# Routing part of the rows early on VectorE, in a fused quantized-linear and mixture-of-experts kernel

### Which function is being tuned?

```python
def _smooth_quant_linear(x, w):
    s = sqrt(max(amax_x, EPS) / max(amax_w, EPS))      # by column: the smooth scale
    xs, ws = x / s, w * s
    ...                                                # scales by row, rounding to int8 range
    return x_q @ w_q.T * x_scale * w_scale.T

def _expert_forward(xe, guw, dw):                      # one batch; two linears, 512 and 256 deep
    gate, up = split(_smooth_quant_linear(xe, guw), 2)
    return _smooth_quant_linear(silu(gate) * up, dw)

x = x + tanh(g_xattn) * vmap(_expert_forward)(layernorm(x), fside, ctx)
xn = layernorm(x)
scores = einsum('btd,ed->bte', xn, Wg)                 # 8 experts
topk_s, topk_i = top_k(scores, 2); probs = softmax(topk_s)
for e in range(8):
    h = silu(xn @ W1[e].T) * (xn @ W2[e].T)            # 352 wide
    y = y + w[..., e:e + 1] * (h @ W3[e].T)            # w: probs at the chosen experts
x = x + tanh(g_ffn) * y
```

### Which lines change?

- The top-2 choice of the first three batches (12 of the 16 row groups) runs in round 4, together with constants; their positions and their slot one-hots run in round 5, where `split_low(2)` stood. Only the last batch's four groups are routed after the rounds.
- `split_low(2)` runs after the row indices, at the head of the weights' arithmetic.
- The slot one-hots are multiplied by row numbers where they are made, one small instruction of VectorE for each row group and choice, in place of a product of the tile one-hot with row numbers; the probabilities are divided by the row numbers, times 2048, to make up for it.
- The counting matmuls are parted in the same way (`first_prefix`, `last_prefix`).
- In round 0 the first smooth scale precedes the second weight maximum.

```diff
+            def route_top(lo, hi):
+                n = hi - lo
+                pref_b = over_rows(pref[:, :], n)
+                for k in range(TOPK):
+                    src, tmp, oh = (scores if k == 0 else sc2)[:, lo:hi, :], tmp_e[:, lo:hi, :], ohs[:, lo:hi, k, :]
+                    step(v.tensor_reduce(top[:, lo:hi, k], src, X, ALU.max))
+                    step(v.tensor_tensor(tmp, src, over_e(top[:, lo:hi, k], n), ALU.is_equal))
+                    step(v.tensor_tensor(tmp, tmp, pref_b, ALU.mult))
+                    step(v.tensor_reduce(pick[:, lo:hi, k], tmp, X, ALU.max))
+                    step(v.tensor_tensor(oh, pref_b, over_e(pick[:, lo:hi, k], n), ALU.is_equal))
+                    if k == 0:
+                        step(v.scalar_tensor_tensor(out=sc2[:, lo:hi, :], in0=oh, scalar=-BIG, in1=src, op0=ALU.mult, op1=ALU.add))
...
+            def route_slots(lo, hi, prefix):
+                for k in range(TOPK):
+                    step(v.tensor_tensor(tmp_e[:, lo:hi, :], ohs[:, lo:hi, k, :],
+                                         prefix[:, :].rearrange("p (i e) -> p i e", e=E), ALU.mult))
+                    step(v.tensor_reduce(pos[:, lo:hi, k], tmp_e[:, lo:hi, :], X, ALU.add))
...
+            def fill_slots(lo, hi):
+                for i in range(lo, hi):
+                    for k in range(TOPK):
+                        last = v.tensor_scalar(row_slot[:, i * TOPK + k, :], iota_h[:, :], slot_of[:, i, k:k + 1],
+                                               row_id[:, i:i + 1], ALU.is_equal, ALU.mult)
+                return last
...
+            def route_first_rows():
+                wait(v, "r_shift_s", B)
+                v.wait_ge(s["prefix"], 1)
+                route_slots(0, FIRST, pA[1][:, 0:FIRST * E])
+                v.wait_ge(s["init_s"], 16)
+                fill_slots(0, FIRST).then_inc(s["slots_s"], 1)
...
                 first_ratio(r)
+                if r == 0:
+                    first_smooth(0)
                 second_weight_max(r)
                 if r == B + 1:
-                    wait(v, "r_shift_s", B)
-                    split_low(2)
+                    route_first_rows()
                 second_scores(r - 2)
-                first_smooth(r)
+                if r == B:
+                    route_constants()
+                    v.wait_ge(s["score_s"], B - 1)
+                    route_top(0, FIRST)
+                if r > 0:
+                    first_smooth(r)
...
-            v.tensor_tensor(row_entry, in_tile, row_b, ALU.mult)
-            iota_pb = iota_p[:, :].rearrange("p (a m) -> p a m", a=1).to_broadcast([P, NTOK, P])
-            v.wait_ge(s["init_s"], 16)
-            for k in range(TOPK):
-                slot_b = slot_of[:, k, :].rearrange("p (j a) -> p j a", a=1).to_broadcast([P, NTOK, P])
-                v.tensor_tensor(in_slot[:, k * NTOK:(k + 1) * NTOK, :], iota_pb, slot_b, ALU.is_equal
-                                ).then_inc(s["table_free"], 1)
+            v.tensor_tensor(in_tile, iota_tb, over_j(tile_of[:, :, :], J, NT), ALU.is_equal).then_inc(s["in_tile_s"], 1)
+            fill_slots(FIRST, NTOK).then_inc(s["late_slots_s"], 1)
...
             v.wait_ge(s["exp_s"], 1)
+            split_low(2)
             step(v.tensor_scalar(den, ex, 1.0, None, ALU.add))
```

More of the change, by code:

```diff
@@ L45 @@
 LOW_BEFORE = {1: 4, 3: 5, 4: 6, 6: 7}
-GAP_STEP = 6 * TOPK
+FIRST = (B - 1) * T
+TOP_STEPS = 6 * TOPK
+SLOT_STEPS = 2 * TOPK + 3
+GAP_STEP = 3 + 2 * TOP_STEPS + SLOT_STEPS
 EPS_LN = 1e-5
@@ L52 @@
 WSCALE = 256.0
+SHARE = 2048.0
 BIG = 3.0e38
@@ L101, in build_program @@
         gate_in = first_space[:, n:n + 2 * I].rearrange("p (a i) -> p a i", a=2)
-        second_space = sb("second_space", [P, WE - WU], F32)
+        second_space = sb("second_space", [P, KI * S + I], F32)
         n = KI * S // 2
@@ L135, in build_program @@
         pref = small("pref", E)
-        ohs = a_flat[:, 0:TOPK * ne].rearrange("p (k i e) -> p k i e", k=TOPK, e=E)
-        tmp_e, sc2, pos_e = (a_flat[:, (TOPK + i) * ne:(TOPK + i + 1) * ne].rearrange("p (i e) -> p i e", e=E) for i in range(3))
-        late_t = a_flat[:, (TOPK + 3) * ne:(TOPK + 3) * ne + NT * E].rearrange("p (t e) -> p t e", e=E)
+        r_flat = xqT[:, :, :].rearrange("p k m -> p (k m)").bitcast(F32)
+        ohs = r_flat[:, 0:TOPK * ne].rearrange("p (i k e) -> p i k e", k=TOPK, e=E)
+        tmp_e = r_flat[:, TOPK * ne:2 * TOPK * ne].rearrange("p (j e) -> p j e", e=E)
+        sc2 = r_flat[:, 2 * TOPK * ne:(2 * TOPK + 1) * ne].rearrange("p (i e) -> p i e", e=E)
+        late_t = r_flat[:, (2 * TOPK + 1) * ne:(2 * TOPK + 1) * ne + NT * E].rearrange("p (t e) -> p t e", e=E)
         h_flat = first_space[:, WU:]
         def pair(i):
-            return h_flat[:, i * TOPK * NTOK:(i + 1) * TOPK * NTOK].rearrange("p (k i) -> p k i", k=TOPK)
+            return h_flat[:, i * TOPK * NTOK:(i + 1) * TOPK * NTOK].rearrange("p (i k) -> p i k", k=TOPK)
         top, pick, prob, pos, tile_of, slot_of, tile_x = (pair(i) for i in range(7))
-        gap, ex, den = pair(7)[:, 0, :], pair(7)[:, 1, :], pair(8)[:, 0, :]
+        gap, ex, den = (h_flat[:, at:at + NTOK] for at in range(7 * TOPK * NTOK, 7 * TOPK * NTOK + 3 * NTOK, NTOK))
         row_no, prob_lo = pair(9), pair(10)
@@ L151, in build_program @@
         unf = h_flat[:, at + 4 * NT:at + 5 * NT]
+        at += 5 * NT
+        start_of = h_flat[:, at:at + TOPK * NTOK]
+        at += TOPK * NTOK
+        J, J1 = TOPK * NTOK, TOPK * FIRST
+        row_share = h_flat[:, at:at + TOPK * NTOK].rearrange("p (i k) -> p i k", k=TOPK)
         used = sb("used", [P, NTOK + 1, E], BF16)
@@ L155, in build_program @@
         n_tiles, n_ends, n_starts, ones_e = small("n_tiles", E), small("n_ends", E), small("n_starts", E), small("ones_e", E)
-        p_hi = sb("p_hi", [P, TOPK, NTOK], F16)
+        p_hi = sb("p_hi", [P, NTOK, TOPK], F16)
         iota_p = small("iota_p", P)
+        iota_h = sb("iota_h", [P, P], F16)
         iota_t = small("iota_t", NT)
@@ L165, in build_program @@
         zeros = x_in[:, 0, :]
-        in_slot = x_in[:, :, :].rearrange("p t d -> p (t d)").bitcast(F16)[:, 0:TOPK * NTOK * P].rearrange("p (j m) -> p j m", m=P)
-        row_entry = xn[:, :, :].rearrange("p t d -> p (t d)").bitcast(F16)[:, 0:TOPK * NTOK * NT].rearrange(
-            "p (j t) -> p j t", t=NT)
+        row_slot = x_in[:, :, :].rearrange("p t d -> p (t d)").bitcast(F16)[:, 0:TOPK * NTOK * P].rearrange("p (j m) -> p j m", m=P)
         prob_entry = second_space[:, :].bitcast(F16)[:, 0:TOPK * NTOK * 2 * NT].rearrange("p (j v t) -> p j v t", v=2, t=NT)
@@ L212, in build_program @@
             wl0 wl1 wl0_late wl1_late whi_s wlo_s
-            rt exp_s used_s prefix table idx_s te_s table_free
+            rt exp_s used_s prefix row_no_s slots_s in_tile_s late_slots_s prob_entry_s table idx_s te_s
             h_pad_s ix_s gather0 gather1 gather2 pXt x_hi_s x_lo_s up gate_s_s h_ready pTt h_hi_s h_lo_s down y_ready add0 add1 add2 init_s"""
@@ L678, in second_scores, with step, over_e, over_rows @@
                               pY[0][:, 0:T * E].rearrange("p (t e) -> p t e", t=T)).then_inc(s["score_s"], 1)
+            n_rt = [0]
+            def step(instruction):
+                n_rt[0] += 1
+                instruction.then_inc(s["rt"], 1)
+                v.wait_ge(s["rt"], n_rt[0])
+            def over_e(ap, n):
+                return ap.rearrange("p (i a) -> p i a", a=1).to_broadcast([P, n, E])
+            def over_rows(ap, n):
+                return ap.rearrange("p (a e) -> p a e", a=1).to_broadcast([P, n, E])
@@ new lines, in over_j @@
+            def over_j(ap, n, m):
+                return ap.rearrange("p i k -> p (i k)").rearrange("p (j a) -> p j a", a=1).to_broadcast([P, n, m])
+            def route_top(lo, hi):
[10 more added lines that the diff above has]
+                        step(v.scalar_tensor_tensor(out=sc2[:, lo:hi, :], in0=oh, scalar=-BIG, in1=src, op0=ALU.mult, op1=ALU.add))
+                v.tensor_tensor(used[:, lo:hi, :], ohs[:, lo:hi, 0, :], ohs[:, lo:hi, 1, :], ALU.add).then_inc(s["used_s"], 1)
+                step(v.tensor_tensor(gap[:, lo:hi], top[:, lo:hi, 1], top[:, lo:hi, 0], ALU.subtract))
@@ new lines, in route_slots @@
+            def route_slots(lo, hi, prefix):
[3 more added lines that the diff above has]
+                    step(v.tensor_reduce(pos[:, lo:hi, k], tmp_e[:, lo:hi, :], X, ALU.add))
+                step(v.tensor_scalar(tile_x[:, lo:hi, :], pos[:, lo:hi, :], 1.0 / P, -0.5 + 1.0 / 512, ALU.mult, ALU.add))
+                step(v.tensor_scalar(tile_x[:, lo:hi, :], tile_x[:, lo:hi, :], ROUND, ROUND, ALU.add, ALU.subtract))
+                step(v.scalar_tensor_tensor(out=slot_of[:, lo:hi, :], in0=tile_x[:, lo:hi, :], scalar=-float(P),
+                                            in1=pos[:, lo:hi, :], op0=ALU.mult, op1=ALU.add))
@@ new lines, in fill_slots, with route_constants @@
+            def fill_slots(lo, hi):
```

(78 more changed lines are left out.)

### What did one profiled run look like?

One profiled execution on the slowest core, in us unless ns is written; L12 is line 12 of the kernel. 1 busy time (PEld: TensorE's weight loads), 2 busy tenths in 40 slices (PEclk: granted clock), 3 DMA queues, 4 the chain that ended last, 5 costly groups with the idle time before them and its releaser, 6 DMA issues.

```text
span 494.0 us, 7950 instructions
## 1 busy us (share of the span) xinstructions
PE 378.5 (77%) x2361; PEld 261.8 (53%) x2362; DVE 258.5 (52%) x483; ACT 227.3 (46%) x378; POOL 181.8 (37%) x200
## 2 busy tenths in 40 slices
PE   0246568767767756317899999999999999999981
PEld 0244555754754635304556566666666666666650
DVE  4468888888875574576675522222222222222220
ACT  1085297497498774331566233333333333333320
POOL 2040345345345231021343654444444444444321
PEclk9758788979979765556999999999999999999997
DMA  6853454914512546706665454544444444444333
GB/s 256 324 238 94 194 234 134 403 61 170 171 43 86 192 180 226 307 22 237 215 154 153 86 89 85 91 85 82 84 84 82 85 85 85 85 85 85 64 44 42
DMA packets 19461, 68.20 MB, mean 138 GB/s; under 512 B 2480, under 2 KB 2480, under 8 KB 15472
## 3 DMA queue, kind: packets, MB, share of 16 engines
q0 software_dynamic: 8736, 20.45, 23.3%
q1 hardware_dynamic: 7008, 40.13, 22.1%
q10 hardware_dynamic: 3696, 7.34, 4.0%
HBM read 49.04 MB, written 18.87 MB: 137 GB/s over the span
## 4 chain that ended last, share of the span: by engine, by line
PE 53%; DVE 23%; ACT 9%; issue 5%; DMA 4%; POOL 4%; POOLq 0%; SPq 0%; ACTq 0%; DVEq 0%
PE pH L1331 26%; PE pY L1348 14%; DVE w_lo L481 5%; PE pA L1315 3%; POOL w_hi L405 3%; PE pB L1339 2%; ACT w_lo L1004 2%; DVE x_st L490 2%; PE pY L1255 2%; PE pA L1149 2%; DMA w_lo<-c_turned 2%; ACT w_hi L873 1%; DVE ws_max L559 1%; PE pH L1149 1%; DVE ax L522 1%
## 5 line engine op out<-in xcount | busy, mean ns | idle before, releaser
L1331 PE MATMUL pH<-w_hi,first_space 128*128 x624 | 148.2, 316 | 4.7 <-DVE first_space L816 4.1
L1331 PE MATMUL pH<-w_lo,first_space 128*128 x312 | 98.6, 316 | 0.0
L1331 PEld LDWEIGHTS pH<-w_hi,first_space 128*128 128x128 f16 x624 | 61.7, 99 | 37.4 <-issue 6.5
L1348 PE MATMUL pY<-w_hi,first_space 128*128 x234 | 76.0, 379 | 1.5 <-DVE first_space L827 1.5
L822 DVE SCALAR_TENSOR_TENSOR csc_bc<-pH,first_space 128x352 f32<-128x352 f32 x39 | 20.4, 524 | 94.2 <-ACT first_space L1070 94.2
L1070 ACT ACTIVATE first_space<-pH 128x352 f32<-128x352 f32 x39 | 18.1, 464 | 106.9 <-PE pH L1331 102.5
L440 POOL DMA_INDIRECT rows<-x_in,turn_ix x33 | 54.7, 1657 | 17.2 <-issue 17.2
L827 DVE TENSOR_TENSOR first_space<-pB,first_space 128x384 f16<-128x384 f32 x39 | 21.7, 557 | 64.3 <-ACT first_space L1074 64.3
L1080 ACT ACTIVATE x_in<-pY,y_tmp 128x512 f32<-128x512 f32 x39 | 26.8, 687 | 56.2 <-PE pY L1348 56.2
L1348 PE MATMUL pY<-w_lo,first_space 128*128 x117 | 44.3, 379 | 0.0
L444 POOL COPY turn_ix<-y_tmp 128x2 uint32 (+1 forms) x34 | 7.2, 212 | 92.3 <-ACT x_in L1080 46.0
(11 more groups left out here) (201 smaller groups left out, 667.2 us busy)
## 6 DMA issues: line engine op xcount, KB each, us to landing
w_stage<-wexp SPq DMA_DIRECT2D x12, 1088.0 KB, 7.0
w_hi<-w_turned SPq DMA_DIRECT2D x4, 1024.0 KB, 6.1
w_hi<-w_t SPq DMA_DIRECT2D x4, 1024.0 KB, 5.7
w_hi<-x_t SPq DMA_DIRECT2D x4, 1024.0 KB, 7.9
rows<-w_hi ACTq DMA_DIRECT2D x4, 1024.0 KB, 5.2
x_in<-x_t SPq DMA_DIRECT2D x3, 1024.0 KB, 7.7
xn_rows<-w_lo ACTq DMA_DIRECT2D x3, 1024.0 KB, 10.5
w_hi<-wexp SPq DMA_DIRECT2D x2, 1088.0 KB, 5.1
```

The costliest lines, as they stand in the source:

```text
L1331: last = pe.matmul(pH[part][:, 0:H], xs[:, k, :], weights(ws, e, lo, lo + H), start=(k == 0 and m == 0), stop=(k == KD - 1 and m == 2))
L1348: last = pe.matmul(pY[0][:, :], hs[:, k, :], weights(ws, e, lo, lo + D), start=(k == 0 and m == 0), stop=(k == KH - 1 and m == 2))
```

### What were the times without the change?

| | before |
|---|---|
| time, median of 3 (lowest to highest) | 496.58 us (496.36 to 497.05) |
| profiled execution, its own time | 495.74 us |
| its span | 494.0 us |
| TensorE busy (matmul) | 378.5 us, 77% |
| VectorE busy | 258.5 us, 52% |
| ScalarE busy | 227.3 us, 46% |
| last copy of scores starts | 200.54 us |
| last of the slots' row indices starts | 218.52 us |
| first subtraction of a gathered tile (`low_x(0)`) starts | 224.56 us |
| staged load of a weight piece, issue to landing | 7.0 us, median of 12 |
| mean granted TensorE clock, 200 to 220 us and 220 to 260 us | 0.50 and 0.87 |

### Did it help?

Slower: a run takes 1.7% more time than it did.

The changed kernel takes 503.92 us (503.13 to 506.50, 4 runs) beside 496.47 us (494.42 to 497.05, 4 runs) for the kernel before (medians). The ratio of the means is 1.0167, 95% interval 1.0120 to 1.0214, so the change makes the kernel 6 to 11 us slower. The profiled execution took 503.59 us, its span is 501.8 us (before: 495.74 and 494.0).

A forecast was written before the change was run, and what follows sets the result against it. The prediction took chains of waits to bound the kernel: loads at the start, VectorE in round 4, late expert weight loads and ScalarE's order in the tail. -2.2 + 2.0 + 5.0 = +4.8 us gave 501.4 us, range 498.0 to 505.0.

The forecast's parts named there:

- The start: Round 0: first smooth scale moved ahead to near 18 us; ScalarE then meets expert 1's weight loads at about 28; -2.2 us.
- Round 4: Routing twelve row groups, 4.3 us after the score copy, delays the critical maximum from 169.78 to near 172.3; +2.0 us.
- The indices: After the last scores, bounded by VectorE alone: row indices about 12 us after the scores instead of 18, 6 earlier.
- The tail as a whole: From last scores to expert loop: late weight loads delay the first gathered tile to about 229.3 us; +5.0 us.
- every link: Tail: expert 2's low split frees expert 3's buffers, expert 4's loads follow in order, ScalarE converts both before the first tile.
- the four loads: Tail: experts 3 and 4, 1,088 KB each, 7.0 us each to landing, partly in a row, ending near 227 us.
- The sum: Whole kernel: -2.2 + 2.0 + 5.0 = +4.8 us, giving 501.4 us.
- The strongest way to the other side: Tail: loads land so fast that the first tile comes with its gather; 6 us kept, about 490.5 us; chance of faster 0.08.

### Why was the prediction right?

The main cause of the slower kernel is the new place of one piece of unrelated work, the low split of expert 2. Expert 3's weights are loaded into the buffers which that split frees, expert 4's loads stand behind them in SyncE's order, and ScalarE converts both experts before it touches the first gathered tile. Moved from 188 us to 212 us, the split had expert 3's loads issued at 214.50 us instead of 191.76, the last piece was there at 230.52, and VectorE stood idle for 15.06 us. With the split put back alone, and all else of the change kept, the kernel took 489.15 us, a ratio of 0.990 to the kernel before, where the full change gives 1.017. The same move made alone in the kernel before gave 1.031: it costs about 15 us, while the rest of the change wins 2.95 us at the start and 6.0 us behind the scores and loses 3.5 us in round 4.

Forecast was 501.4 us, within 498.0 to 505.0, slower with a chance of 0.87, as -2.2 us at the start, +2.0 in round 4 and +5.0 behind the scores. Measured were 503.92 us, 7.5 more than the 496.47 us before.

- **The start was to win 2.2 us.** It won 2.95 us, by the run with the scale put back. That ScalarE would meet the first expert's high split was right: the split began at 24.91 us behind a wait for its load. The loads were there at 24.91 and 27.56 us, earlier than the 28 us assumed for both; in the kernel before, this split already began at 27.06 us.
- **Round 4 was to lose 2.0 us.** It lost 3.5 us (2.9 against the kernel in which only the split was moved); this term was too small. The forecast's own start of the next maximum, 172.3 us against 169.78, is a loss of 2.5, rounded down to 2.0. The choice and its constants took 5.7 us of VectorE (163.95 to 169.69) instead of 4.3. Most steps took 0.25 or 0.26 us, near the 0.28 forecast, but four of them took 0.37 to 0.67 us, together 1.2 us more. All four start within 165.76 to 168.58 us, while GpSimd scales the second linear's weights.
- **The indices were to come about 12 us after the scores.** They came after 11.95 us, against 17.98 before. This gain of 6.0 us is real and, with the split in its old place, it is kept: the first tile then begins 17.98 us after the scores instead of 24.02.
- **The tail as a whole was to lose 5.0 us.** It lost 9.1 us from the last scores to the first tile (33.12 us against 24.02). The direction and every link (buffer, order on SyncE, order on ScalarE) were as foretold, but the size was too small, by the step that had the four loads done near 227 us. The last piece came at 230.52. The forecast gave four pieces 12 us and left out the gathers that share the DMA engines. At the 344 GB/s seen, four pieces alone need 13.0 us and the four gathered tiles another 3.1. Part of the miss is rounding: the forecast's own first tile, 229.3 us against 223.86, is 5.4 us later, and the sum took 5.0.
- **The sum.** The two traces give -4.0 us at round 4's score copy (2.95 us of it by the early scale), +3.5 up to the last scores and +9.1 up to the first tile: 8.6 us, of which 7.8 are left at the end of the span, against 4.8 forecast. Most of the error is the tail's 4.1 us. That the time fell inside the range is partly luck: the three terms as the runs measured them (-2.95, +3.5, +9.1) add up to +9.6 us, more than the 8.4 us by which the top of the range stood above the time before. The 1.1 us by which this execution was ahead at the start, beyond what the early scale gave, and the 0.8 us that got lost behind the first tile brought it back in.
- **The strongest way to the other side**, 490.5 us if the loads landed in time, is what the kernel does when the loads are issued early: with the split put back it took 489.15 us. In the changed kernel the last piece landed 12.76 us after its issue, far too late for that way.

On the four long steps of round 4: the Trainium skill, page "SBUF — State Buffer", section "SBUF: two separate sides", states that VectorE instructions with two SBUF inputs and GpSimd instructions that read SBUF exclude each other for a whole instruction. The trace agrees: the four long steps all have two SBUF inputs, and the maxima among them, with one input, kept their 0.25 us (165.76 and 167.35 us).

### What carries over to other kernels?

Before an instruction is moved because its engine has idle time elsewhere, list what its semaphore releases. Here it was not the next computation but the buffers that the loads of expert 3 and, behind them, expert 4 waited for, and the price was 15 us, set by the transfer time of the loads (4.46 MB and 1.05 MB of gathers at 344 GB/s, 16 us), not by the 4.75 us of the instruction. An engine that works in order and waits for prefetched data ahead of urgent work has no cost as long as the prefetch is early. When the prefetch slips, it carries the whole delay over to the urgent work, and here the order alone was worth 6.8 us at tile 0: with the first tile's conversion ahead of the high splits the ratio fell from 1.017 to 1.004.

### What did the runs show of the hardware?

GpSimd's first two gathers took longer to issue where VectorE's low split ran beside them. GpSimd's timelines of the changed kernel and of the one with the split put back:

```profile
212.44 3.11 POOL L446 DMA_INDIRECT xn<-xn_rows,y_tmp  x1 [24.63 <-DVE y_tmp L845]
215.86 1.80 POOL L446 DMA_INDIRECT xn<-xn_rows,y_tmp  x1 [0.31 <-issue]
```

```profile
212.04 1.21 POOL L446 DMA_INDIRECT xn<-xn_rows,y_tmp  x1 [24.64 <-DVE y_tmp L847]
213.56 0.97 POOL L446 DMA_INDIRECT xn<-xn_rows,y_tmp  x1 [0.31 <-issue]
```

The same 3.11 and 1.80 us stand in the kernel before with the split moved alone, at 217.79 and 221.21 us, and in the two other kernels whose split runs there; in the kernel before, without a split there, they are 1.21 and 0.98 us. The third gather of the changed kernel, at 217.96 us, behind the end of the split but with the experts' loads still on their way, took 0.95 us (0.94 with the split put back): the issue was slow beside the split, not beside the loads. Durations on GpSimd are rough, but they agree in all six kernels. The first tile was turned by TensorE 7.95 us after its gather began (212.44 to 220.39) instead of 3.68 (212.04 to 215.72). Of the 4.27 us, 1.90 lie in the issue itself and 2.37 behind it, where the experts' loads ran at the same time; that the loads caused this second part was not tested. In the changed kernel it cost nothing, since ScalarE came to the tile only at 232.44.

The Trainium skill, same page and section, says in its box on descriptors that GpSimd can't write the descriptors of a DMA which it issues while VectorE holds the port that they share; it tells this of VectorE's two-port modes. The rows above agree in direction; whether the split, with its two SBUF inputs, holds that port, no run here shows.
